# A four-block Flamingo-style layer stack: where the experts' next first weights, the head's spreads and a norm, and the routed additions are done

**Profile.** One profiled execution on the slowest core, in us unless ns is written; L12 is line 12 of the kernel. 1 busy time (PEld: TensorE's weight loads), 2 busy tenths in 40 slices (PEclk: granted clock), 3 DMA queues, 4 the chain that ended last, 5 costly groups with the idle time before them and its releaser, 6 DMA issues. The chain is left out here.

```text
span 811.1 us, 15016 instructions
## 1 busy us (share of the span) xinstructions
PE 666.6 (82%) x4947; PEld 613.2 (76%) x4948; DVE 510.2 (63%) x1271; ACT 328.9 (41%) x554; POOL 226.7 (28%) x336
## 2 busy tenths in 40 slices
PE   3798943898999889999734668686997889999995
PEld 3566633898999889998733446466997889999995
DVE  6844553788544786445577687794665775565556
ACT  7544313556333554334363354326432523343331
POOL 7532342000000000000064666367001711011152
PEclk9999855999999999999967789989998999999998
DMA  7999217544300359500040001000004411111124
GB/s 279 418 417 400 81 42 258 186 145 183 109 26 26 126 165 304 194 26 26 19 131 26 26 1 53 0 1 1 1 1 143 183 47 43 36 52 52 34 72 141
DMA packets 22997, 90.70 MB, mean 112 GB/s; under 512 B 4402, under 2 KB 8755, under 8 KB 17363
## 3 DMA queue, kind: packets, MB, share of 16 engines
q1 hardware_dynamic: 15794, 68.64, 22.9%
q0 software_dynamic: 7168, 21.63, 8.9%
HBM read 50.94 MB, written 45.61 MB: 119 GB/s over the span
## 5 line engine op out<-in xcount | busy, mean ns | idle before, releaser
L1559 ACT ACTIVATE e_h<-psum,e_be 128x256 f32<-128x256 f32 x144 | 67.6, 474 | 142.6 <-PE psum L52 140.1
L50 PE MATMUL psum<-e_h_hi,e_w_hi 128*128 128x256 f32 x384 | 110.3, 287 | 6.2 <-DVE e_w_lo L1631 5.5
L51 PE MATMUL psum<-e_h_lo,e_w_hi 128*128 128x256 f32 x384 | 107.9, 281 | 0.0
L52 PE MATMUL psum<-e_h_hi,e_w_lo 128*128 128x256 f32 x384 | 107.8, 281 | 0.0
L1623 DVE CAST e_h_hi<-e_h 128x256 fp32r<-128x256 f32 x144 | 43.5, 302 | 83.2 <-ACT e_h L1559 83.2
L1894 ACT ACTIVATE vz<-psum,fb 128x256 f32<-128x256 f32 x112 | 52.5, 475 | 99.9 <-PE psum L52 99.7
L50 PEld LDWEIGHTS psum<-e_h_hi,e_w_hi 128*128 128x128 f32 x384 | 72.3, 188 | 9.7 <-DVE e_w_lo L1631 8.8
L52 PEld LDWEIGHTS psum<-e_h_hi,e_w_lo 128*128 128x128 f32 x384 | 72.4, 188 | 0.0
L51 PEld LDWEIGHTS psum<-e_h_lo,e_w_hi 128*128 128x128 f32 x384 | 72.4, 188 | 0.0
L1625 DVE TENSOR_TENSOR e_h_lo<-e_h,e_h_hi 128x256 fp32r<-128x256 f32 x144 | 61.3, 425 | 4.9
L50 PE MATMUL psum<-e_gT_hi,e_w_hi 128*128 128x256 f32 x192 | 55.8, 291 | 9.5 <-DVE e_w_lo L1698 7.8
(11 more groups left out here) (415 smaller groups left out, 2144.2 us busy)
## 6 DMA issues: line engine op xcount, KB each, us to landing
xs<-zeros SPq DMA_DIRECT2D x18, 1024.0 KB, 17.6
e_w_raw<-in_W SPq DMA_DIRECT2D x18, 1024.0 KB, 5.2
ys<-zeros SPq DMA_DIRECT2D x6, 1024.0 KB, 24.1
ys<-e_yo POOLq DMA_DIRECT2D x14, 256.0 KB, 3.5
e_xg<-xs POOLq DMA_DIRECT2D x13, 256.0 KB, 6.5
e_w_raw<-in_W SPq DMA_DIRECT2D x6, 512.0 KB, 8.0
f_w_lo<-fw SPq DMA_DIRECT2D x6, 512.0 KB, 7.0
ys<-x_norm POOLq DMA_DIRECT2D x10, 256.0 KB, 2.5
```

The costliest lines, as they stand in the source:

```text
L50: nc.tensor.matmul(out, wh, xh, start=start, stop=False)
L51: nc.tensor.matmul(out, wh, xl, start=False, stop=False)
L52: return nc.tensor.matmul(out, wl, xh, start=False, stop=stop)
L1559: nc.scalar.activation(h32[:, m % RING], ps[:, HIDDEN_BANKS[m % RING], 0:SLOT], ACT.Gelu, bias=be[:, m:m + 1]).then_inc(gelu_ok, 1)
```

**Starting point.**

| what | us |
|---|---|
| median of 3 runs (811.11 to 812.29) | 811.75 |
| the profiled execution, its own time | 812.6 |
| its span | 811.1 |
| TensorE busy | 666.6 (82%) |
| VectorE busy | 510.2 (63%) |
| ScalarE busy | 328.9 (41%) |
| GpSimd busy | 226.7 (28%) |
| TensorE busy in 142 to 404 us (experts) | 244.80 of 262 |
| TensorE busy in 404 to 439 us (start of the attention) | 14.45 of 35 |
| TensorE busy in 439 to 600 us (softmax attention) | 121.38 of 161 |
| last gather's four issues in the softmax loop | 458.67 to 463.41 |
| last product of TensorE starts | 801.36 |

**Task.**

```python
x = x + tanh(g_xattn[0]) * sigmoid_attention(layernorm(x), ctx)
# a router picks one of 8 experts for each token (argmax)
h = gelu(n @ W1[e] + b1[e])          # 256 -> 1024
h = gelu(h @ W2[e] + b2[e])          # 1024 -> 512
x = x + tanh(g_ffn[0]) * (h @ W3[e] + b3[e])      # n = layernorm(x), 512 -> 256
# softmax cross attention: 16 heads, 64 keys a batch, masked
x = x + tanh(g_xattn[1]) * softmax_attention(layernorm(x), ctx)
# one of 2 routed experts plus a shared one, both relu, 256 -> 1024 -> 256
x = x + tanh(g_ffn[1]) * (routed(x_n, top1) + shared(x_n))
```

**Change tried.**

- Experts: the split of the first weights is a function `first_weights(v)`. It is called once ahead of the loop and then at the end of each visited expert's body for the next visit; for that, one more load of W1 (of expert 0) follows the last one. The last result of an expert is drained (`finish`) at the end of its body and no more inside the next expert's first slot. The first transposed slot is evicted ahead of the loop.
- TensorE runs one loop over all slots and reads each slot's visit number from a table that VectorE computes (`visit`). In the first block of the second layer the products with the high weights are all taken before those with the low weights.
- Head of the softmax attention: the low part of the keys lies in another buffer; the first spread comes after the third gather and a later wait, the fourth gather before the softmax loop, the other three spreads in the loop's second to fourth passes; the third batch's norm stands before the first query's low part.
- Last stage: eight of the sixteen routed additions come before the shared additions of the last unit but one, eight before those of the last, each group of four behind its own gather.

```diff
--- before.py
+++ after.py
@@ -745,7 +746,8 @@
         ctx_hi, ctx_lo = (k[n][:, 0, T // 2:].rearrange("p (c b t n) -> p c b t n", c=C, b=B, t=2) for n in ("xT_hi", "xT_lo"))
         kw_hi, kw_lo = (k[n][:, 1, T // 2:].rearrange("p (w c d) -> p w c d", w=2, c=C) for n in ("xT_hi", "xT_lo"))
         plain = pT[:].rearrange("p j n -> p (j n)")
-        kT, kT_hi, kT_lo = (plain[:, a * B * C * KEYS:(a + 1) * B * C * KEYS] for a in range(3))
+        kT, kT_hi = (plain[:, a * B * C * KEYS:(a + 1) * B * C * KEYS] for a in range(2))
+        kT_lo = oT_lo[:, 0, :]
 
         def of_head(t, h):
             return t[:, :, :, h * KEYS:(h + 1) * KEYS].rearrange("p b c n -> p (b c) n")
@@ -790,7 +792,7 @@
             def spread(b):
                 for c in range(C):
                     last = nc.gpsimd.tensor_tensor(kz_lo[:, b, c].rearrange("p (h n) -> p h n", n=KEYS),
-                                                   by_head(kT_lo)[:, b * C + c:b * C + c + 1, :].to_broadcast([P, HPC, KEYS]),
+                                                   by_head(f32(kT_lo))[:, b * C + c:b * C + c + 1, :].to_broadcast([P, HPC, KEYS]),
                                                    k["head_rows"][:, :, None].to_broadcast([P, HPC, KEYS]), ALU.mult)
                 last.then_inc(kzl_ok, 1)
 
@@ -798,12 +800,13 @@
             gather(0)
             pool.wait_ge(yg_ok[0], 16 * TB)
             gather(1)
-            pool.wait_ge(kTl_ok, 1)
-            spread(0)
             pool.wait_ge(yg_ok[1], 16 * TB)
             gather(2)
-            for b in range(1, B):
-                spread(b)
+
+            pool.wait_ge(tl1_ok, 1)
+            spread(0)
+            pool.wait_ge(yg_ok[2], 16 * TB)
+            gather(3)
             for n in range(NT + 1):
                 if n < NT:
                     pool.wait_ge(mx_ok, n + 1)
@@ -813,9 +816,8 @@
                     pool.wait_ge(sum_ok, n)
                     nc.gpsimd.tensor_tensor(sc[:, (n - 1) % 3], sc[:, (n - 1) % 3],
                                             rden[:, (n - 1) % 2, :, None].to_broadcast([P, HEADS, KEYS]), ALU.mult).then_inc(nm_ok, 1)
-                if n == 1:
-                    pool.wait_ge(yg_ok[2], 16 * TB)
-                    gather(3)
+                if 1 <= n < B:
+                    spread(n)
                 if n in W1_AT:
                     h = W1_AT.index(n)
                     pool.wait_ge(f1h_ok, h + 1)
@@ -1048,10 +1050,10 @@
                     last = nc.vector.tensor_tensor(vz[r, b, :, a * HD:(a + 1) * HD], src[r, :, a, :],
                                                    bv[r, :].rearrange("p (j a d) -> p j a d", a=2, d=HD)[:, :, a, :], ALU.add)
                 last.then_inc(vz_ok, 1)
+            norm_1(2)
             dve.wait_ge(fb_ld, 32)
             q_lo(0)
             transposed_lo(1, th1_ok, tl1_ok)
-            norm_1(2)
             dve.wait_ge(cap_ok, 2)
             for n in range(TICKS):
                 b, r = divmod(n, TB)
@@ -1462,6 +1464,7 @@
         spare, count = sb("r_spare", [P, E0]), sb("r_count", [P, SLOTS0 + 1])
         past, rowf = sb("r_past", [P, SLOTS0 + 1, E0]), sb("r_rowf", [P, SLOTS0 + 1])
         rows = sb("r_rows", [1, SLOTS0 + 1], I32)
+        skip, visit, visit_ok = sb("r_skip", [P, SLOTS0 + 1, E0]), sb("r_visit", [1, SLOTS0 + 1], I32), sem("visit_ok")
         bounds, posy = sb("r_bounds", [P, E0]), sb("r_posy", [P, NT])
         after, gone = sb("r_after", [P, NT, E0]), sb("r_gone", [P, NT])
         consts, r_link, r_oh_ok, r_ranked, r_pos_ok, meta_ok, rows_ok = (
@@ -1472,7 +1475,7 @@
         @block.sync
         def _(sp):
             sp.dma_start(b12[:], io["b12"]).then_inc(b_ld, 16)
-            sp.wait_ge(meta_ok, 2)
+            sp.wait_ge(meta_ok, 3)
             with sp.Fori(0, E0) as e:
                 n0, n1, v = slots_of(nc, sp, meta, e, SLOTS0)
                 with sp.If(n0 < n1):
@@ -1488,6 +1491,10 @@
                     sp.wait_ge(w3l_ok, v + 1)
                     sp.dma_start(w3_raw[:], io["W3"][bass.ds(e * P, P)]).then_inc(w3_ld, 16)
                 sp.end_ifs()
+
+            visits = sp.value_load(meta[0:1, E0:E0 + 1], min_val=1, max_val=E0)
+            sp.wait_ge(w1l_ok, visits * W1Q + 1)
+            sp.dma_start(w1_raw[:], io["W1"][0:P]).then_inc(w1_ld, 16)
 
             for which in range(2):
                 for f in range(E1 + 1):
@@ -1536,7 +1543,7 @@
             pool.wait_ge(rows_ok, 1)
             pool.wait_ge(k["scat0"], 16 * NT)
             pool.dma_start(xg[:], bucket_of(0)).then_inc(xg_ld, 16)
-            pool.wait_ge(meta_ok, 2)
+            pool.wait_ge(meta_ok, 3)
             with pool.Fori(0, E0) as e:
                 n0, n1, v = slots_of(nc, pool, meta, e, SLOTS0)
                 with pool.If(n0 < n1):
@@ -1579,26 +1586,29 @@
             none = k["ident"][:, None, :]
             flat = vz[:].rearrange("p b j d -> p (b j d)").rearrange("p (a n) -> p a n", n=P)
             nc.scalar.activation(flat, none.to_broadcast([P, B * PAIRS * 2 * HD // P, P]), ACT.Copy, scale=0.0)
+            def first_weights(v):
+                act.wait_ge(w1_ld, 16 * v + 16)
+                for h in range(1, W1Q):
+                    w = slice(h * Q1, (h + 1) * Q1)
+                    nc.scalar.activation(w1_hi[:, w], w1_raw[:, w], ACT.Copy).then_inc(w1h_ok, 1)
+
             act.wait_ge(zero_ok, 1)
-            act.wait_ge(meta_ok, 2)
+            first_weights(0)
+            transposed(0)
+            act.wait_ge(meta_ok, 3)
             with act.Fori(0, E0) as e:
                 n0, n1, v = slots_of(nc, act, meta, e, SLOTS0)
                 with act.If(n0 < n1):
                     nc.scalar.activation(warm[:, 1:2], warm[:, 0:1], ACT.Gelu)
-                    act.wait_ge(w1_ld, 16 * v + 16)
-                    act.wait_ge(hb_done, n0 * BL + 1)
-                    for h in range(1, W1Q):
-                        w = slice(h * Q1, (h + 1) * Q1)
-                        nc.scalar.activation(w1_hi[:, w], w1_raw[:, w], ACT.Copy).then_inc(w1h_ok, 1)
-                    with act.If(v < 1):
-                        transposed(0)
-                    act.end_ifs()
                     act.wait_ge(be_ok, v + 1)
                     slot(n0, v)
                     with act.If(n0 + 1 < n1):
                         with act.Fori(n0 + 1, n1) as s:
                             slot(s)
                     act.end_ifs()
+
+
+                    first_weights(v + 1)
                 act.end_ifs()
 
         @block.vector
@@ -1623,8 +1633,8 @@
                     nc.vector.tensor_copy(h_hi[:, m], h32[:, m % RING]).then_inc(hh_ok, 1)
                     dve.wait_ge(hh_ok, n + 1)
                     nc.vector.tensor_tensor(h_lo[:, m], h32[:, m % RING], f32(h_hi[:, m]), ALU.subtract).then_inc(hl_ok, 1)
-                    if m == FINISH_AT:
-                        finish(s, v + 1 if first else v + 2)
+                    if m == FINISH_AT and not first:
+                        finish(s, v + 2)
                     if first and m in W2_AT:
                         i = W2_AT.index(m)
                         dve.wait_ge(w2h_ok, v * M2 + i + 1)
@@ -1663,14 +1673,19 @@
                                                 op0=ALU.mult, op1=ALU.add))
             nc.vector.tensor_copy(meta[0:1, 0:E0], word[0:1, :]).then_inc(meta_ok, 1)
             nc.vector.tensor_copy(meta[0:1, E0:E0 + 1], seen[0:1, E0:E0 + 1]).then_inc(meta_ok, 1)
+            nc.vector.tensor_copy(meta[0:1, E0 + 1:E0 + 2], ends[0:1, E0:E0 + 1]).then_inc(meta_ok, 1)
 
             link(nc.vector.tensor_scalar(spare[:], slots[:], -1.0, float(UNITS), ALU.mult, ALU.add))
             link(nc.vector.tensor_tensor(past[:], count[:, :, None].to_broadcast([P, SLOTS0 + 1, E0]),
                                          ends[:, None, 1:E0 + 1].to_broadcast([P, SLOTS0 + 1, E0]), ALU.is_ge))
-            link(nc.vector.tensor_tensor(past[:], past[:], spare[:, None, :].to_broadcast([P, SLOTS0 + 1, E0]), ALU.mult))
-            link(nc.vector.tensor_reduce(rowf[:], past[:], AX.X, ALU.add))
+            link(nc.vector.tensor_tensor(skip[:], past[:], spare[:, None, :].to_broadcast([P, SLOTS0 + 1, E0]), ALU.mult))
+            link(nc.vector.tensor_reduce(rowf[:], skip[:], AX.X, ALU.add))
             link(nc.vector.tensor_tensor(rowf[:], rowf[:], count[:], ALU.add))
             nc.vector.tensor_copy(rows[:], rowf[0:1, :]).then_inc(rows_ok, 1)
+
+            link(nc.vector.tensor_tensor(past[:], past[:], some[:, None, :].to_broadcast([P, SLOTS0 + 1, E0]), ALU.mult))
+            link(nc.vector.tensor_reduce(rowf[:], past[:], AX.X, ALU.add))
+            nc.vector.tensor_copy(visit[:], rowf[0:1, :]).then_inc(visit_ok, 1)
 
             link(nc.vector.tensor_copy(posy[:], k["pos0"][:]))
             link(nc.vector.tensor_tensor(after[:], posy[:, :, None].to_broadcast([P, NT, E0]),
@@ -1680,33 +1695,35 @@
             link(nc.vector.tensor_scalar(gone[:], gone[:], -float(SLOT), float(SLOT), ALU.mult, ALU.add))
```

(73 more changed lines are left out.)

**Estimate beforehand.** TensorE was taken to bound the expert stage. From 811.75 us, +2.5 for the expert stage, -2.5 for the attention's head and -4.8 for the tail gave 807.0 us, range 802.5 to 811.5.

**Outcome.** Faster: a run takes 1.6% less time than it did.

The changed kernel takes 799.12 us (median of 4 runs, 794.53 to 801.95) against 811.43 us (4 runs) of the kernel before: a ratio of 0.9842, 95% interval 0.981 to 0.9874 (the ratios here are estimates with an interval of their own and not the quotients of the two medians). I had forecast 807.0 us, range 802.5 to 811.5. It is faster by more than twice what I forecast.

The account below looks back on a forecast made before the run.

Parts of the forecast that it names:

- The step that failed: Expert stage, VectorE: the drain (0.76 us) and 1.5 us loop overhead put the first hidden block about 1.4 us later.
- my forecast of the stage: Expert stage: 1 to 5 us slower, less about 1 us for the earlier last drain: +2.5 us.
- the removed wait for first weights: Expert stage, TensorE between experts: converting the next first weights early removes at most 1.6 us each time.
- the second layer's: Expert stage, TensorE's wait for second weights' low parts: taking high products first removes at most 0.9 us each time.
- The index read: Expert stage: reading the expert's index for every slot adds an estimated 0.3 us to each slot.
- The earlier last drain: Expert stage: draining the last result earlier takes about 1 us off.
- The head: Softmax attention's head: norm moved, first bounding about 1.7 us earlier; last gather leaves the loop, three spreads enter; gain 2.5 us.
- The tail: Last stage: twelve of sixteen routed additions run earlier, while TensorE computes the last two units; 4.8 us gained.
- nothing new takes the additions' place: Tail: TensorE ends by 801.6, so nothing replaces the moved additions and 4.8 us is gained.
- The rival: Expert stage: eleven slot changes cost TensorE 1 us more each, 11 against 7.3 us gained; 815 us; chance of slower 0.10.

**Why the prediction was wrong.**

**The main cause.** The kernel became 12.3 us faster, and in the traces the expert stage became 7.5 us shorter (291.25 to 283.72 us), the softmax attention 3.0 us and the tail 2.4 us. With the expert part alone the kernel took 802.26 us, by the ratio 7.1 us less than the kernel before. In the expert stage the cause is the move of the next first weights' split, and of the drain, to the end of the expert's body: with that alone the stage was 6.55 us shorter, with only the one loop over slots and the new order of products 0.9 us. With the drain put back and all else changed the stage took 285.61 us, so the split is the larger part. VectorE needs 3.0 us for the split. It began the split 1.80 us after the old expert's last low part and now begins it at once; TensorE's idle time in the first slot after a change fell from 2.60 to 1.21 us, with the same 21.26 us of busy time.

**The step that failed: "VectorE ... drains the last result (0.76 us) before it reaches the bias copy, whose own loop overhead is 1.5 us", so the first hidden block comes 1.4 us later.** I had read 1.5 us of loop instructions ahead of the bias copy and laid them behind the moved work, as if they took VectorE's time wherever they stand. The rows show them only where the copy had nothing queued ahead of it. With the split and the drain queued ahead, the copy started at most 0.02 us after the drain. From the last expert's last low part to the first hidden block it took 4.42 us instead of 4.65 us: 0.23 us earlier, not 1.4 us later. Five such changes make, as an estimate, some 8 of the 10 us by which my forecast of the stage missed (+2.5 us forecast, -7.5 us measured).

**The waits that went and the one that came.** I put at most 1.6 us on the removed wait for first weights and 0.9 us on the second layer's, and expected the second layer to wait for hidden parts instead. That is what happened, but with less than I feared. In a first slot the waits for first weights (1.56 us) and for second weights (1.03 us) are gone, and 1.10 us for hidden parts came. Had the first hidden block come 1.4 us later than before and not 0.23 us earlier, that wait would be some 2.7 us by my estimate and the gain gone. With the drain put back into the first slot, that block came 0.74 us earlier still and TensorE's idle time fell from 1.21 to 0.60 us. VectorE's chain adds up to the same 1.39 us for a first slot: 0.23 us up to the first hidden block, 0.44 us up to the eighth, where VectorE's blocks now follow each other without a wait for TensorE's products, 0.34 us by the new order of products, 0.38 us with the drain gone, which shows at the fourth block of the second layer. With the loop and the order alone a first slot was 0.34 us shorter.

**The index read: right in size.** An estimate of 0.3 us for each slot; the slots that change no expert went from 20.28 to 20.57 us. With the one loop and the order alone they took 20.53 us. The read was not parted from the loop around it.

**The earlier last drain: too small.** About 1 us was forecast; from TensorE's last product to the next stage 7.52 us became 5.67 us, 1.85 us less. With the drain put back that stretch was 9.84 us.

**The head: right in size, in part by luck.** 2.5 us forecast, 3.0 us in the traces. The first bounding comes 2.7 us sooner after the stage's start (1.7 us forecast) and then waits for TensorE; the third tile's subtraction comes 8.1 us sooner. The three profiled kernels with the new head took 208.0 to 209.4 us in this stage, the five with the old one 210.9 to 213.7 us. Why only 3 of the 8 us are left at its end was not tried. The traces show one thing that goes with it: with the new head TensorE's granted clock was at its lower level for 61 to 68 us of the stage, with the old one for 57 to 58 us, but for one kernel, where it was 70 us and the stage took 213.7 us. The head's part was not run alone, so what the norm and what the gather are worth is not shown.

**The tail: mechanism right, size off.** The term "4.8 us gained" was the twelve early additions in full, with gathers that land when they did. With the tail part alone it measured 3.85 us, the gathers 0.92 us late; in the changed kernel 2.4 us, the gathers 2.41 us late. The cause was shown by holding back the three early output stores: the gathers' data then came 31.8 us after the last slot's store instead of 33.7 us (31.3 us in the kernel before). Why the delay is 2.4 us in the changed kernel and 0.9 us with the tail part alone stays open. I wrote that nothing new takes the additions' place; the stores did, as they too had moved forward, beside the gathers.

**The rival** was that the eleven slot changes would cost TensorE 1 us each, and the time be 815 us. It rested on the same late bias copy and fell with it: six of them cost 0.29 us each, and the five that change the expert became 1.39 us shorter.

**What to carry to other kernels.**

- Before adding an "issue" gap ahead of an instruction to a chain, ask what will stand queued ahead of it after the change. Here 1.50 us of it vanished behind 3.7 us of work that was ready.
- When a wait is removed, ask which wait comes next and price that one. Here 2.6 us of TensorE's waits went from a first slot and 1.2 us of others came. Count the short waits too: those of over 0.3 us alone fell by 8.6 us from 142 us on, while the five first slots gave 7.0 us.
- Additions or evictions that are moved forward pull their stores with them. Price what those stores run beside.

**What the runs showed of the hardware.**

- The "issue" time ahead of VectorE's bias copy, loop and register instructions among it, was 1.50 us (mean of five) with nothing queued and at most 0.02 us behind 3.7 us of queued work.
- Four gathers of 128 rows whose last one was waited for 1.9 to 2.0 us alone (five profiles) were waited for 2.2, 2.7 and 3.0 us beside output stores of 512 KB each (three profiles).
- The same attention code ran with TensorE's granted clock at its lower level, 1.2 GHz, for 57.3 to 57.8 us in four profiles and 70.4 us in a fifth, and took 210.9 to 211.4 us and 213.7 us.
- VectorE can stand behind GpSimd. In the kernel before, one of its 0.16 us operations took 2.62 us while GpSimd's first spread ran; with the spread elsewhere it took 0.16 us:

```profile
421.31 2.62 DVE L91 SCALAR_TENSOR_TENSOR s_ln_rstd<-s_ln_tmp,s_ln_rstd 128x4 f32<-128x4 f32 x1
421.87 2.04 POOL L792 TENSOR_TENSOR kz_lo<-s_pT,head_rows 128x512 fp32r<-128x512 f32 x2
```

```profile
415.39 0.16 DVE L91 SCALAR_TENSOR_TENSOR s_ln_rstd<-s_ln_tmp,s_ln_rstd 128x4 f32<-128x4 f32 x1
...
418.32 1.28 DVE L950 SCALAR_TENSOR_TENSOR x_res<-x_norm,tg,x_res 128x1024 f32<-128x1024 f32 x1 [2.57 <-DMA x_norm<-ys,pos]
```

The 2.5 us so won bought nothing there: the next norm waits for its gather, and began 16.4 us after the stage's start before and 16.6 us after. All five profiles with the first spread there show 2.61 to 2.62 us for this operation, all three with it elsewhere 0.16 us. In all five it ends within 0.04 us of the spread. That the two engines stood in each other's way is read from these rows and was not tried by itself. The Trainium skill, "SBUF — State Buffer", section "SBUF: two separate sides", says that VectorE and GpSimd share a pair of ports as an exclusive lock; these rows agree with it.
